# The lower bound of a clipped softmax taken inside VectorE's weighing

**Trace summary.** The page is one execution under the profiler, slowest core; times in us unless marked ns, Lnnn a source line. Parts: engine busy times, 40 slices in busy tenths (PEclk is TensorE's granted clock), DMA queues, the critical chain, the costliest instruction groups (busy, mean ns, idle before and its releaser), DMA issues. The chain is left out here.

```text
span 1625.9 us, 44876 instructions
## 1 busy us (share of the span) xinstructions
PE 1237.4 (76%) x18543; PEld 1174.0 (72%) x18544; DVE 1259.8 (77%) x2302; ACT 546.2 (34%) x1096; POOL 373.9 (23%) x211
## 2 busy tenths in 40 slices
PE   4767777399999999999994004888856888888468
PEld 3356767399899999999993004787755887888368
DVE  7888888766566565665667998999988999999733
ACT  0047777400000000000002873333335777777311
POOL 1400000000000000000001012888862665656300
PEclk6858777699999999999997556999997999999789
DMA  0012222375475565654563683555513444543293
GB/s 10 0 46 109 105 103 109 109 249 190 151 240 204 161 196 194 213 194 164 203 213 110 225 298 123 204 201 189 200 68 117 144 159 149 164 146 122 96 343 101
DMA packets 74936, 256.85 MB, mean 158 GB/s; under 512 B 17999, under 2 KB 19576, under 8 KB 74732
## 3 DMA queue, kind: packets, MB, share of 16 engines
q1 hardware_dynamic: 59996, 211.70, 38.6%
q10 hardware_dynamic: 14400, 40.97, 6.5%
q0 software_dynamic: 336, 1.20, 0.3%
HBM read 168.15 MB, written 85.68 MB: 156 GB/s over the span
## 5 line engine op out<-in xcount | busy, mean ns | idle before, releaser
L1248 PE MATMUL psum<-work,count 128*128 128x192 f16 x6250 | 521.4, 247 | 30.7 <-issue 30.7
L1248 PEld LDWEIGHTS psum<-work,count 128*128 128x128 f16 x6250 | 519.7, 98 | 32.5 <-issue 31.8
L1171 DVE SCALAR_TENSOR_TENSOR work<-psum,small,work 128x96 f32<-128x96 f32 x250 | 79.5, 318 | 177.4 <-PE psum L1248 177.3
L1585 PE MATMUL psum<-count 128*128 128x98 f16 x625 | 113.1, 209 | 134.5 <-DVE count L1632 98.2
L1852 PE MATMUL psum<-count 128*128 128x100 f16 (+1 forms) x1875 | 181.4, 207 | 44.5 <-DVE count L1941 30.7
L1852 PEld LDWEIGHTS psum<-count 128*128 128x128 f16 x1875 | 162.7, 98 | 55.3 <-issue 36.0
L929 ACT ACTIVATE work<-work 128x1248 f32<-128x1248 f32 (+1 forms) x6 | 7.2, 1203 | 576.9 <-DVE work L912 576.8
L1917 POOL TENSOR_TENSOR count<-count 128x1000 bf16<-128x1000 f32 (+1 forms) x75 | 160.8, 2143 | 122.0 <-ACT count L1901 122.0
L1624 POOL TENSOR_TENSOR count<-count 128x970 bf16<-128x970 f32 (+1 forms) x75 | 166.7, 2236 | 91.2 <-ACT count L1617 91.2
L1853 PE MATMUL psum<-count 128*128 128x100 f16 (+1 forms) x1875 | 180.8, 207 | 0.0
L1853 PEld LDWEIGHTS psum<-count 128*128 128x128 f16 x1875 | 164.4, 98 | 0.0
(11 more groups left out here) (286 smaller groups left out, 2695.7 us busy)
## 6 DMA issues: line engine op xcount, KB each, us to landing
x<-bucket_rows_by_src SPq DMA_DIRECT2D x100, 400.0 KB, 4.6
onehots_by_src<-x ACTq DMA_DIRECT2D x100, 400.0 KB, 4.3
count<-bucket_rows_by_dst SPq DMA_DIRECT2D x50, 800.0 KB, 4.4
count<-onehots_by_src SPq DMA_DIRECT2D x50, 800.0 KB, 4.3
count_f<-count SPq DMA_DIRECT2D x25, 800.0 KB, 6.8
count<-count_turned SPq DMA_DIRECT2D x25, 800.0 KB, 5.8
count<-count_f SPq DMA_DIRECT2D x17, 800.0 KB, 4.3
count_turned<-x SPq DMA_DIRECT2D x25, 416.0 KB, 2.4
```

The costliest lines, as they stand in the source:

```text
L1248: last = nc.tensor.matmul(bank[i % BANKS], count16[:, j, i * P:(i + 1) * P], y[par][:, j, :], start=(j == 0), stop=(j == TILES - 1))
L1585: nc.tensor.matmul(ps[:, at:at + GW], node_hot[SRC][t % 2][:, s, :], high[:, s, :], start=True, stop=False, skip_group_check=True)
```

**Starting point.**

| What | us |
| --- | --- |
| Time before, median of 3 (lowest, highest) | 1625.02 (1624.86, 1630.6) |
| Profiled execution: its own time, its span | 1627.73, 1625.9 |
| Dot attention's groups, first weighing to last, start to start | 1256.4 to 1522.3 |
| Stretch 1350 to 1400: busy VectorE, TensorE, ScalarE, GpSimd | 47.80, 43.07, 36.31, 29.53 |
| The 75 weighings (L1948): 50 of 1000 elements, 25 of 500 | 59.5 and 17.0 |
| The 75 steps of the second clip (L1908) | 16.5 and 7.8 |
| All in SBUF, 1248 elements, one instruction: tensor-tensor (L912), scalar-tensor-tensor (L921) | 1.457, 1.459 |

**Task.**

```python
q = (embeds[rows] @ qW).reshape(e, HEADS, dh)
k = (embeds[cols] @ kW).reshape(e, HEADS, dh)
v = (embeds[cols] @ vW).reshape(e, HEADS, dh)
scores = jnp.clip(jnp.einsum('ehd,ehd->eh', q, k), -10.0, 10.0)
exp_s = jnp.exp(scores)
norms = jax.ops.segment_sum(exp_s, rows, num_segments=nvar)[rows]
w = exp_s / (norms + 1e-08)
res = jax.ops.segment_sum(w[:, :, None] * v, rows, num_segments=nvar).reshape(nvar, d)
return embeds + res
```

**Change tried.** The first clipping step on ScalarE still forms relu(10 - s). The second, relu(20 - that), goes; the exponential now takes the first step's output with scale -1 and another bias, so its result has no lower bound yet. The weighing on VectorE takes the maximum of that and a constant, the exponential of the lower bound with the same power of two, and multiplies by the value, all in one scalar-tensor-tensor instruction in place of a tensor-tensor. In it the weights are the first source and the values in PSUM the second, the other way round than before. The step's scratch tile now alternates with the group.

```diff
--- before.py
+++ after.py
@@ -1722,7 +1722,7 @@
     h, sq = tiled(sw.take(TILES * D)), tiled(sw.take(TILES * D))
     sw.take(GW + 2 * D + 2)
     w = sw.take(QKV)[0:D, :]
-    exp_bias, twenty = sw.take(1), sw.take(1)
+    exp_bias, least = sw.take(1), math.exp(-10.0) * 2.0 ** -SCALE
     below = [sw.take(GROUP * HEADS) for _ in range(2)]
     iota16 = sw.take(P, F16)
     hT = region.take(NPAD)[0:D, :]
@@ -1745,7 +1745,7 @@
     RING = 8
     names = ["hot_%d%d" % (v, p) for v in range(2) for p in range(3)]
     S = {k: nc.alloc_semaphore("dot_" + k) for k in names + [
-        "cols", "q_done", "q_copied", "k_done", "multiplied", "reduced", "capped", "clipped", "v_done"]}
+        "cols", "q_done", "q_copied", "k_done", "multiplied", "reduced", "capped", "v_done"]}
     S.update(m["slots_done"])
     nodes = Turned(nc, m, h, hT, "dot")
 
@@ -1773,8 +1773,7 @@
 
     def set_up(pool):
         nc.gpsimd.memset(w[:, 2 * D:QKV], 0.0).then_inc(zeroed, 1)
-        nc.gpsimd.memset(exp_bias, -10.0 - SCALE * math.log(2.0))
-        nc.gpsimd.memset(twenty, 20.0)
+        nc.gpsimd.memset(exp_bias, 10.0 - SCALE * math.log(2.0))
         nc.gpsimd.iota(iota16, [[1, P]], base=0, channel_multiplier=0, allow_small_or_imprecise_dtypes=True)
 
     def turn_nodes(pe):
@@ -1903,11 +1902,9 @@
                         n = groups[j][2]
                         w = n * HEADS
                         act.wait_ge(S["reduced"], j + 1)
-                        nc.scalar.activation(below[0][:, 0:w], score[j % 2][:, 0:w], ACT.Relu, scale=-1.0, bias=m["small"][:, 590:591]).then_inc(S["capped"], 1)
+                        nc.scalar.activation(below[j % 2][:, 0:w], score[j % 2][:, 0:w], ACT.Relu, scale=-1.0, bias=m["small"][:, 590:591]).then_inc(S["capped"], 1)
                         act.wait_ge(S["capped"], j + 1)
-                        nc.scalar.activation(below[1][:, 0:w], below[0][:, 0:w], ACT.Relu, scale=-1.0, bias=twenty).then_inc(S["clipped"], 1)
-                        act.wait_ge(S["clipped"], j + 1)
-                        nc.scalar.activation(weight[j % 2][:, 0:w], below[1][:, 0:w], ACT.Exp, bias=exp_bias).then_inc(S["exped"], 1)
+                        nc.scalar.activation(weight[j % 2][:, 0:w], below[j % 2][:, 0:w], ACT.Exp, scale=-1.0, bias=exp_bias).then_inc(S["exped"], 1)
 
             @block.gpsimd
             def _(pool):
@@ -1945,9 +1942,9 @@
                         dve.wait_ge(S["exped"], i + 1)
 
                         after(dve, S["low_done"], i - 1)
-                        nc.vector.tensor_tensor(heads(banks(value[i % 2], n, VW), VH), heads(group_of(4, n, VW), VH),
-                                                weight[i % 2][:, 0:n * HEADS].rearrange("p (b i) -> p b i", i=PER_BANK * HEADS).unsqueeze(3).broadcast_to([P, n // PER_BANK, PER_BANK * HEADS, VH]),
-                                                ALU.mult).then_inc(S["weighed"], 1)
+                        nc.vector.scalar_tensor_tensor(heads(banks(value[i % 2], n, VW), VH),
+                                                       weight[i % 2][:, 0:n * HEADS].rearrange("p (b i) -> p b i", i=PER_BANK * HEADS).unsqueeze(3).broadcast_to([P, n // PER_BANK, PER_BANK * HEADS, VH]),
+                                                       least, heads(group_of(4, n, VW), VH), ALU.max, ALU.mult).then_inc(S["weighed"], 1)
                     if j < G:
                         n = groups[j][2]
                         dve.wait_ge(S["multiplied"], j + 1)
```

**Predicted.** The prediction took VectorE to set the dot attention's pace: 6 us off for the ended waits less 2.7 for the new form, about 3.3 us off 1625.0, gave 1621.7 us, with a range from 1617.0 to 1626.5.

**Effect.** About level: a run takes 0.44% less time than it did.

| | before | after |
| --- | --- | --- |
| Time, median of 7 runs each (lowest, highest), us | 1626.07 (1624.86, 1630.99) | 1619.68 (1615.84, 1625.22) |
| Profiled execution: its own time, its span, us | 1627.73, 1625.9 | 1617.27, 1615.4 |
| Dot attention, first one-hot instruction to the last of its 25, start to start, us | 1249.8 to 1507.0: 257.2 | 1246.6 to 1497.1: 250.5 |
| The same first instruction to the last addition of a scattered sum (L1932, after L1929), us | 1249.84 to 1526.16: 276.32 | 1246.58 to 1515.55: 268.97 |

The ratio is 0.9956, with a 95% interval from 0.9936 to 0.9977: 6.4 us less by the medians, 7.2 us by the ratio. The two profiled spans are 10.5 us apart. Of that, 7.35 us lie in the dot attention, where the change is: 6.7 us between its first and last one-hot instruction, and 0.65 us in the last row of tiles behind it.

The account below looks back on a forecast made before the run.

Parts of the forecast that it names:

- The size of one wait: Dot attention, VectorE before the weighing of five: exponential 0.35 us earlier takes 0.20 to 0.28 us off each row.
- The count of the waits: Dot attention: VectorE waits for the exponential once in each of 25 rows, before the weighing of five, 5.2 us in all.
- the weighings of ten would give nothing: Dot attention, VectorE's weighings of ten: nothing comes off, since the exponential is there first.
- the price of the new form: VectorE's weighings as scalar-tensor-tensor: 0 to 73 ns more each, 0 to 5.5 us over 75; half taken, 2.7 us.
- The way to the other side: Dot attention: full 73 ns paid 75 times, VectorE's gap kept by another wait; about 1630.5 us, no chance of its own.

**Why the prediction was right, and which term of it was off.**

**The main cause.** VectorE sets the pace of the dot attention, and of the 25 weighings of five, one in each row of tiles, all but the last had to wait for the exponential. Taking one small step from ScalarE's chain ended that wait, and the row went from 10.82 to 10.52 us. From the first one-hot instruction to the last the stage went from 257.2 to 250.5 us, and with the last row of tiles from 276.32 to 268.97, 7.35 us less. With ScalarE's step gone and the weighing left in its old form (so without the lower bound) the two lengths were 250.6 and 269.0 us; with the weighing's new form alone and all of ScalarE's steps they were 257.2 and 276.3. So the gain comes from the wait, and nothing from the new instruction.

**The size of one wait was read rightly.** The prediction took 0.20 us of idle time a row, and up to 0.08 us more, since instructions that wait for nothing start before the one ahead has ended by the records: 5 to 7 us in all. The multiplication and the weighing of five came 0.28 us closer together, from 1.36 to 1.08 us start to start. That makes 24 x 0.28 = 6.7 us of the stage's 7.35; whoever counts the idle time alone has 24 x 0.20 = 4.8 us. The rest of the row's 0.30 us is rounding and the 10 ns by which the weighing of five lasts less when it needn't wait.

**The count of the waits was misread, at little cost.** The prediction put all 25 waits, 5.2 us, ahead of weighings of five. In the kernel before 24 stood there, 4.8 us, and one of 0.39 us stood ahead of a weighing of ten in the last row of tiles. That one went too: the weighing, 1.04 us behind its multiplication before, stood 0.69 behind after, 0.35 us less. The last weighing of five had waited 1.49 us, and still waited 1.15 us in the kernel after.

**That the weighings of ten would give nothing held but for that one, by a small margin.** In the other rows of tiles one of the two tens started 0.12 us after the exponential's end, the other 1.29 us. With a fourth small step added to ScalarE in the kernel before, the row grew by 0.50 us: half of it at the five and half at the first of the tens, nothing at the other. The stage took 11.9 us more from first to last one-hot instruction. So of three groups in a row one had to wait before the change, one was just in time, and one had over a microsecond of room.

**The step that failed was the price of the new form.** The prediction held a scalar-tensor-tensor of 318 ns against a tensor-tensor of 245, both over 96 elements from PSUM, put the 73 ns down to the form with a source in PSUM, and charged half of it 75 times, 2.7 us. It costs nothing: with a constant as scalar the two forms took 1188 ns each over 1000 elements. What costs is a column of per-partition scalars in place of a constant, 61 ns with either source first. The compared instruction had such a column (it reads a tile named small beside its two sources), the new weighing has a constant. The pair over 1248 elements that the prediction found equal, 1459 and 1457 ns, had a constant too (0.0), so PSUM was not the only thing in which its two pairs differed. The prediction named the constant as a reason to charge only half; the runs show that nothing was due. Of the 73 ns over 96 elements 12 stay open.

The page "DVE: scalar operands, raw-bit mode, write accounting and state across instructions" of the Trainium skill says in its section "Scalar operands" that the engine converts each partition's value of a pointer scalar to fp32 on load. The 61 ns are this case's measurement, and no run here shows whether it is this load that takes them.

Without the 2.7 us the same sum gives 6 us off 1625.0, so 1619.0 instead of the predicted 1621.7; over seven runs the kernel before had 1626.07, from which the same 6 us give 1620.1. Measured were 1619.68 us, a ratio of 0.9956: within the range of 1617.0 to 1626.5 and within 0.5%, at almost twice the forecast gain of 3.3 us. So the time fell in the range by the right wait, and a charge that wasn't due took it 2 us off.

**The way to the other side** was that the full 73 ns would be paid and that another engine's signal would end VectorE's gap where the exponential's had. Neither came: the weighing of five started 1.08 us behind the multiplication, the same as when the exponential came 0.50 us early (with the other clipping step and the upper bound removed too; the stage's rows then took 250.5 us again). So no more time can be had in these rows from ScalarE's small steps.

**What to carry to other kernels.**

A step taken from a helper engine is worth what it puts on the engine that sets the pace, place by place: here 0.28 us in one group of three and, but for one place at the stage's end, nothing in the others, though ScalarE was freed of some 24 us. Find the slack of each place by the helper's end against the waiting instruction's start, and add the overlap that an instruction without a wait gets. Read that overlap at the same pair of instructions: the weighing of ten starts 0.09 us before its multiplication ends (1384.79 + 1.16 and 1385.86), but the multiplication ahead of it starts 0.14 us after the sum ends (1383.51 + 1.14 and 1384.79), in the same kernel. When two instructions are compared for a form's price, match every operand, the scalar's kind too.

**What the runs showed that was not expected.**

- A column as scalar lengthened VectorE's scalar-tensor-tensor by 61 ns (1188 to 1249 ns over 1000 elements), and by about as much over 500 (668 to 731).
- On ScalarE a relu over 40 elements took 238 ns without a column as bias and 329 with one, 221 and 312 over 20: 91 ns more each time. The Trainium skill's page "ScalarE: Activation LUTs", section "What ACT_TABLE_LOAD costs", has about 93 ns for each pointer operand of an activation; the trace agrees. This is why the step added in one of the runs, which has no such column, put only 0.26 us on ScalarE's chain, where the step that the change removes takes 0.35.
- A weighing over 500 elements lasted 679 ns when it had waited for its signal and 669 when it had not, in the same form. What makes the 10 ns was not tried.
- The propagation layer's matmuls (L1248), the same in all kernels, took from 528.8 to 536.9 us in the profiled runs. These 8 us are more than the effect studied, so the stage's own length told more than the whole time.
